# Last attention: heads as pairs in partition halves, scores in 64-row products, one query projection per pair

## The edit

Heads 2p and 2p+1 lie in partitions 0 to 63 and 64 to 127 of the same tiles. A projection gives the queries of both. A score is three 64-row products (high by high, low by high, high by low), and in the second pass a fourth of two rows for the maxima; they are issued in turn for head 0 into one bank and for head 1 into the other. A step is one unit of both heads: five steps a pair, a lead of eight steps. The copy of the queries by GpSimd is gone. The unit that held the last key block of both heads is now one unit for each.

```diff
     HEADS, HD, U = 16, 64, SEQ // P
     PAIRS, QB = HEADS // 2, LOCAL // P
     SCALE = HD ** -0.5
-    ROWS = HD + 2
-    LEAD = 16
+    LEAD = 8
 
     FIRST = (((3, 0, 512, 0),), ((3, 512, 512, 0),), ((2, 256, 512, 0),), ((1, 0, 512, 0),), ((0, 0, 256, 0), (2, 0, 256, 256)))
 
     SECOND = ([((e, 0, 0),) for e in (0, 1)] + [((e, 8 - k, 0), (e, k, HALF * k)) for k in (1, 2, 3) for e in (0, 1)]
-              + [((0, 4, 0), (1, 4, 256))])
-
-    TOGETHER = ((0, 1), (2, 3), (4, 5), (6, 7), (8,))
-    WEIGH_AT = (3, 5, 7, 9, 10)
+              + [((e, 4, 0),) for e in (0, 1)])
+
+    TOGETHER = ((0, 1), (2, 3), (4, 5), (6, 7), (8, 9))
     ADDS = 2 * (U - 1)
-    N1, N2, SLOTS = len(FIRST), len(SECOND), 10
-    LOWS = HEADS * N1
-
-    def unit(i):
-        return i // SLOTS * N2 + i % SLOTS if 0 <= i < PAIRS * SLOTS and i % SLOTS < N2 else None
+    N1, N2, SLOTS = len(FIRST), len(SECOND), len(TOGETHER)
+    STEPS = PAIRS * SLOTS
...
     LAST = PAIRS - 1
-    MAX_AT, TURN_MAX_AT, LOW_MAX_AT = 9 - LEAD, 11 - LEAD, 12 - LEAD
-    SUM_AT, INVERT_AT, CONTEXT_AT, PROJECT_AT = 13, 13, 15, 17
+    MAX_AT, TURN_MAX_AT, LOW_MAX_AT = N1 - 1 - LEAD, N1 - LEAD, N1 - LEAD
+    SUM_AT, INVERT_AT, CONTEXT_AT, PROJECT_AT = 6, 7, 7, 8
...
-        qa, qb = sb("q_high_low", [P, HEADS, LOCAL], F32R), sb("q_high", [P, HEADS, LOCAL], F32R)
-        ka, kb_low = sb("k_high", [P, SEQ], F32R), sb("k_low", [P, SEQ], F32R)
+        q_high, q_low = sb("q_high", [P, PAIRS, LOCAL], F32R), sb("q_low", [P, PAIRS, LOCAL], F32R)
+        key_high, key_low = sb("k_high", [P, SEQ], F32R), sb("k_low", [P, SEQ], F32R)
+        m_rows, units_row = sb("m_rows", [P, 2, LOCAL], F32R), sb("units_row", [P, P], F32R)
...
-                for row, part in ((HD, m_high), (HD + 1, m_low)):
-                    dst = qb[row:row + 1, 2 * p:2 * p + 2, :].rearrange("o h (b q) -> o (h b) q", q=P)
+                if p >= 2:
+                    sp.wait_ge(s_done, (p - 1) * N2)
+                row, at = m_rows[:].ap[0][0], m_rows[:].offset + p % 2 * LOCAL
+                for n, part in enumerate((m_high, m_low)):
+                    dst = bass.AP(m_rows[:].tensor, at + n * row, [[HD * row, 2], [P, QB], [1, P]])
                     sp.dma_start(dst.bitcast(F32), part[:, p % 2, :].bitcast(F32)).then_inc(m_in, 16)
...
-            for n, (t, value) in enumerate(((kb_low[HD:ROWS, :].bitcast(F32), 1.0), (qb[HD:ROWS].bitcast(F32), 0.0), (ones[:], 1.0), (max1[:], -3e38))):
...
-            for h in range(HEADS):
-                pool.wait_ge(q_high, h + 1)
-                nc.gpsimd.tensor_copy(qb[0:HD, h, :], qa[0:HD, h, :]).then_inc(q_copied, 1)
-            pool.wait_ge(q_copied, HEADS)
+            pool.wait_ge(setup, 3)
...
+            def maxima(t, head):
+                h, k, u = t // N1 * 2 + head, t % N1, 2 * t + head
                 dve.wait_ge(p1_done, u + 1)
-                scores = pP[u % 2]
+                scores = pP[head]
...
             for i in range(-LEAD, END):
-                if i + LEAD < LOWS:
-                    maxima(i + LEAD)
+                first = i + LEAD < STEPS
+                if first:
+                    maxima(i + LEAD, 0)
+                if 0 <= i < STEPS:
+                    add_near(2 * i)
+                    add_near(2 * i + 1)
+                if first:
+                    maxima(i + LEAD, 1)
                 if pair_at(i, MAX_AT) is not None:
                     row_maxima(pair_at(i, MAX_AT))
-                if unit(i) is not None:
-                    add_near(unit(i))
                 if pair_at(i, LOW_MAX_AT) is not None:
                     low_maxima(pair_at(i, LOW_MAX_AT))
...
+            for p in range(PAIRS):
+                act.wait_ge(q_done, p + 1)
+                nc.scalar.activation(q_high[:, p, :], pQ[p % 4][:], ACT.Copy, scale=SCALE).then_inc(q_high_in, 1)
...
             for i in range(-LEAD, END):
-                if pair_at(i, TURN_MAX_AT) is not None:
-                    high_maxima(pair_at(i, TURN_MAX_AT))
-                if unit(i) is not None:
-                    exps(unit(i))
                 if pair_at(i, INVERT_AT) is not None and pair_at(i, INVERT_AT) < LAST - 1:
                     logarithm(pair_at(i, INVERT_AT))
                     reciprocal(pair_at(i, INVERT_AT))
+                if pair_at(i, TURN_MAX_AT) is not None:
+                    high_maxima(pair_at(i, TURN_MAX_AT))
+                if 0 <= i < STEPS:
+                    exps(2 * i)
+                    exps(2 * i + 1)
...
         @block.tensor
         def _(pe):
-            def first_pass(u):
-                h, k = u // N1, u % N1
+            def first_pass(t):
+                p, k = t // N1, t % N1
                 if k == 0:
-                    pe.wait_ge(q_ready, h + 1)
-                    pe.wait_ge(q_copied, h + 1)
-                if u >= 2:
-                    pe.wait_ge(p1_max, u - 1)
+                    pe.wait_ge(q_ready, p + 1)
                 for b, key, w, at in FIRST[k]:
-                    queries = slice(b * P, (b + 1) * P)
-                    nc.tensor.matmul(pP[u % 2][:, at:at + w], qa[:, h, queries], ka[:, key:key + w], start=True, stop=False, skip_group_check=True)
-                    ins = nc.tensor.matmul(pP[u % 2][:, at:at + w], qb[0:ROWS, h, queries], kb_low[0:ROWS, key:key + w], start=False, stop=True,
-                                           skip_group_check=True)
-                ins.then_inc(p1_done, 1)
+                    queries, keys = slice(b * P, (b + 1) * P), slice(key, key + w)
+                    last = (b, key, w, at) == FIRST[k][-1]
+                    for n, (q, kk) in enumerate(((q_high, key_high), (q_low, key_high), (q_high, key_low))):
+                        for head in (0, 1):
+                            if n == 0 and at == 0 and t:
+                                pe.wait_ge(p1_max, 2 * t - 1 + head)
+                            rows = slice(head * HD, (head + 1) * HD)
+                            ins = nc.tensor.matmul(pP[head][:, at:at + w], q[rows, p, queries], kk[rows, keys], start=(n == 0), stop=(n == 2),
+                                                   skip_group_check=True)
+                            if last and n == 2:
+                                ins.then_inc(p1_done, 1)
...
-            def second_pass(n):
-                p, s = n // N2, n % N2
-                if s == 0:
+            def second_pass(t):
+                p, group = t // SLOTS, t % SLOTS
+                if group == 0:
                     pe.wait_ge(m_in, 32 * (p + 1))
-                if n >= 2:
-                    pe.wait_ge(e_done, n - 1)
-                for head, kb, at in SECOND[s]:
-                    h, keys, queries = 2 * p + head, slice(kb * P, (kb + 1) * P), slice(kb * HALF, LOCAL)
-                    dst = pS[n % 2][:, at:at + LOCAL - kb * HALF]
-                    nc.tensor.matmul(dst, ka[:, keys], qa[:, h, queries], start=True, stop=False, skip_group_check=True)
-                    ins = nc.tensor.matmul(dst, kb_low[0:ROWS, keys], qb[0:ROWS, h, queries], start=False, stop=True, skip_group_check=True)
-                ins.then_inc(s_done, 1)
+                segments = SECOND[TOGETHER[group][0]]
+                for k, (_, kb, at) in enumerate(segments):
+                    keys, queries = slice(kb * P, (kb + 1) * P), slice(kb * HALF, LOCAL)
+                    for n in range(4):
+                        for head in (0, 1):
+                            if k == 0 and n == 0 and t:
+                                pe.wait_ge(e_done, 2 * t - 1 + head)
+                            rows = slice(head * HD, (head + 1) * HD)
+                            if n == 3:
+                                two = slice(head * HD, head * HD + 2)
+                                stationary, moving = units_row[two, :], m_rows[two, p % 2, queries]
+                            else:
+                                stationary, moving = (key_high, key_high, key_low)[n][rows, keys], (q_high, q_low, q_high)[n][rows, p, queries]
+                            ins = nc.tensor.matmul(pS[head][:, at:at + LOCAL - kb * HALF], stationary, moving, start=(n == 0), stop=(n == 3),
+                                                   skip_group_check=True)
+                            if k == len(segments) - 1 and n == 3:
+                                ins.then_inc(s_done, 1)
 
...
-                for k in range(len(SECOND[units[-1]])):
+                for k in range(len(SECOND[units[0]])):
                     for head in (0, 1):
-                        s = units[head] if len(units) == 2 else units[0]
-                        _, kb, at = SECOND[s][k if len(units) == 2 else head]
-                        if len(units) == 1 and k:
-                            continue
+                        s = units[head]
+                        _, kb, at = SECOND[s][k]
...
-            for h in range(HEADS):
-                if h in (2, 3):
-                    pe.wait_ge(k_ready, h - 1)
```

(93 more changed lines are left out.)

## The computation

```python
# DIM 128, HEADS 16, DIM_HEAD 64, one key and value head for all query heads, n = 1024
q = (x @ Wq).reshape(b, n, HEADS, DIM_HEAD).transpose(0, 2, 1, 3) * scale
kv = x @ Wkv
k, v = (kv[..., :DIM_HEAD], kv[..., DIM_HEAD:])
sim = jnp.einsum('bhid,bjd->bhij', q, k)
...
bias = rel_emb[rp_bucket]          # depends on the distance; constant from 128 on
sim = sim + jnp.transpose(bias, (2, 0, 1))[None] * bias_scale
sim = jnp.where(causal_mask[None, None], -neg, sim)
attn = jax.nn.softmax(sim, axis=-1)
out = jnp.einsum('bhij,bjd->bhid', attn, v)
return out.transpose(0, 2, 1, 3).reshape(b, n, INNER) @ Wout + bout
```

## Baseline

| | |
|---|---|
| median of 3 runs | 991.72 us (987.68 to 994.4) |
| span of the profiled execution, slowest core | 986.0 us (cores 970.0 to 986.0) |
| granted clock of core 0 | 0.849 |
| PE busy, whole span | 774.0 us (78%) |
| 779 to 800 us: PE, DVE, ACT, POOL busy | 19.73, 15.75, 3.48, 1.83 us; clock 0.63 |
| 800 to 930 us: PE, DVE, ACT, POOL busy | 128.48, 73.58, 64.26, 72.02 us; clock 0.96 |

### Its profile

How to read it: one execution, slowest core, us unless ns; L and a number is a source line. 1 busy time by engine, 2 the same in 40 slices (tenths; PEclk the granted TensorE clock), 3 DMA queues, 4 the chain that set the end, 5 groups by cost and what they waited for, 6 DMA issues and landing times. The chain is left out here.

```text
span 986.0 us, 11580 instructions; the slowest of 8 cores (970.0 to 986.0 us)
## 1 busy us (share of the span) xinstructions
PE 774.0 (78%) x3941; PEld 426.6 (43%) x3941; DVE 625.6 (63%) x1288; ACT 478.2 (48%) x712; POOL 358.4 (36%) x268
## 2 busy tenths in 40 slices
PE   2756889998775848898896269995895999999757
PEld 1311334443332548454664112233673466666445
DVE  6885889999667332321643457995865756666364
ACT  2543126678432610448571246992792424645536
POOL 3900129999421000430000014921413325564550
PEclk9859569999887885899897656997897959999969
DMA  4234271440000380000054736201100000000000
GB/s 122 79 110 144 63 148 35 102 105 8 1 0 1 111 158 3 1 0 1 1 172 104 247 121 218 59 7 44 29 1 1 0 1 2 1 2 1 1 1 11
DMA packets 43171, 54.65 MB, mean 55 GB/s; under 512 B 7985, under 2 KB 33075, under 8 KB 42606
## 3 DMA queue, kind: packets, MB, share of 16 engines
q1 hardware_dynamic: 43113, 53.92, 19.9%
HBM read 45.06 MB, written 7.80 MB: 54 GB/s over the span
## 5 line engine op out<-in xcount | busy, mean ns | idle before, releaser
L1336 POOL TENSOR_TENSOR l0aa_e<-l0aa_e,l0aa_et 128x1024 f32<-128x1024 f32 (+1 forms) x53 | 112.4, 2152 | 42.4 <-ACT l0aa_e L1485 42.4
L2466 POOL TENSOR_TENSOR l1b_total<-l1b_total,l1b_e 128x448 f32<-128x448 f32 (+6 forms) x105 | 73.9, 733 | 76.7 <-ACT l1b_e L2607 51.9
L1522 DVE TENSOR_REDUCE l0aa_low<-l0aa_pP 128x8 f32<-128x1024 f32 x72 | 85.8, 1219 | 16.5 <-PE l0aa_pP L1360 15.3
L3120 ACT ACTIVATE l1aa_e<-l1aa_e 128x1536 f32<-128x1536 f32 x48 | 71.1, 1483 | 24.2 <-DVE l1aa_e L3150 14.1
L1485 ACT ACTIVATE l0aa_e<-l0aa_pS 128x512 f32<-128x512 f32 x108 | 60.7, 593 | 24.1 <-PE l0aa_pS L1392 15.2
L128 POOL TENSOR_TENSOR ahead_ln_rstd<-ahead_ln_var_eps,minus_half 128x4 f32<-128x4 f32 x6 | 7.6, 1272 | 177.4 <-DVE ahead_ln_var_eps L77 177.4
L1353 PE MATMUL l0aa_pP<-l0a_ks,l0a_qs 96*128 96x512 bf16 (+1 forms) x192 | 56.3, 407 | 17.0 <-PEq L54 9.4
L3083 PE MATMUL l1aa_pS<-l1a_qs,l1a_ks 72*128 72x512 bf16 (+3 forms) x192 | 47.6, 381 | 27.1 <-DMA l1a_ks<-l1a_kr 20.5
L3152 DVE SCALAR_TENSOR_TENSOR l1aa_e<-l1aa_pS,l1a_ceiling 128x1536 f32<-128x1536 f32 x32 | 54.1, 1750 | 5.6 <-PE l1aa_pS L3083 5.6
L2607 ACT ACTIVATE l1b_e<-l1b_bank 128x512 f32<-128x512 f32 x56 | 33.1, 593 | 45.2 <-DVE l1b_bank L2524 45.0
L1392 PE MATMUL l0aa_pS<-l0a_qs,l0a_ks 128*128 128x512 bf16 (+2 forms) x192 | 47.4, 334 | 6.4 <-ACT l0aa_e L1485 3.6
(11 more groups left out here) (515 smaller groups left out, 1887.8 us busy)
## 6 DMA issues: line engine op xcount, KB each, us to landing
f_wB<-l0f_weights SPq DMA_DIRECT2D x16, 512.0 KB, 6.4
l0aa_et<-l0a_table SPq DMA_DIRECT2D x4, 1536.0 KB, 9.6
l1b_near_q<-n_L_attn_b_near_by_query SPq DMA_DIRECT2D x1, 3072.0 KB, 13.4
l0aa_et<-l0a_table SPq DMA_DIRECT2D x4, 512.0 KB, 11.1
l0a_qs<-l0a_qd SPq DMA_DIRECT2D x16, 96.0 KB
l0a_ks<-l0a_kd SPq DMA_DIRECT2D x16, 96.0 KB
l1a_ceiling<-in_causal_ceiling SPq DMA_DIRECT2D x1, 1536.0 KB, 8.9
l1a_qs<-l1a_qc SPq DMA_DIRECT2D x16, 96.0 KB
```

Source lines behind the costliest of these rows:

```text
L1336: nc.gpsimd.tensor_tensor(es, es, t, ALU.mult).then_inc(multiplied, heads)
L1522: nc.vector.tensor_reduce(low1[:, t, :], pP[TURN[quad, t]][:].rearrange("p (u t) -> p u t", t=P), AX.X, ALU.min).then_inc(p1_low, 1)
L2466: nc.gpsimd.tensor_tensor(rows, rows, e[:, s - 2, at:at + LOCAL - kb * HALF], ALU.add).then_inc(added, 1)
L3120: nc.scalar.activation(es, es, ACT.Exp, scale=1 / ROOT).then_inc(e_done, 1)
```

## On the chip

The kernel now needs 3.0% more time.

The changed kernel takes 1018.82 us (median of 4 runs, 1015.91 to 1045.43) against 989.7 us before (median of 4 runs): ratio 1.0299, 95% interval 1.0255 to 1.0343, so about 29 us slower. Ratios leave out runs in which the cores of one die show a lower clock, as in the highest one here. The slowest core of the profiled execution spans 1015.6 us, before 986.0 us.

A forecast was written before the change was run, and what follows sets the result against it. The last attention's score loop, bound by TensorE, was expected to wait on VectorE through coupled banks: -7 us (projection) + 11 (coupling, eight pairs) + 2 (lead) = +6, to 998 us, between 975 and 1017.

The forecast's parts named there:

- slower as the likeliest way: Whole kernel: slower by over 1% given chance 0.38, within 1% 0.32, faster by over 1% 0.3.
- one term was set to nothing: Second pass of the last attention: four rounds for four products with heads side by side, so no gain or loss.
- Two 64-row products side by side: Score products: two in different row halves likely run together; first pass 3.45 against 4.6 us a pair, second pass unchanged.
- Coupling through the two banks and the logarithm: Score loop: TensorE waits for VectorE; step 3.5 us, pair 17.5 against 16.6, logarithm some 0.5 more; eight pairs about +11 us.
- The delay by the logarithm: Score loop: the logarithm before the exponentials delays each pair once more, some 0.5 us.
- The base: Second pass before the change: 16.6 us per pair of heads, from 797.0 to last issue at 929.5 us.
- The projection of half as many products: Before the first score: eight of sixteen head projections go, 0.86 us each, about 6.9 us saved on the path.
- The lead: Eight steps of lead, emptied by VectorE alone, cost about 2 us more.
- The named strongest way to the other side: Score loop: waits overlap better, TensorE's work stays the bound, 1.15 us a pair gained; with projections 976 us.

## Review

### Why the prediction was wrong

The kernel was forecast at 998 us, 975 to 1017, with slower as the likeliest way; it came out at 1018.8 us, slower by 3.0% (2.6 to 3.4), outside the range. The way was right, and several terms were; one term was set to nothing and is the largest. A pair is two heads of the last attention. The first pass computes their scores for the row maxima, the second pass computes them again with the maxima taken off, and the lead is the eight steps in which the first pass runs alone.

- **Main cause: the two-row product in the second pass.** The prediction said that the second pass takes four rounds for what were four products, "so nothing". In time it went from 5.2 to 7.8 us a pair at full clock, 2.6 of the 3.3 us that a pair lost. The fourth round has 2 rows among rounds of 64, and in the trace neither its weights nor those of the round after it are loaded ahead: in one unit 192-column rounds that otherwise start 0.09 to 0.11 us apart were followed by the 2-row one after 0.20 us and the next 64-row one after 0.29 us more. With only that product made 64 rows tall (62 of them zero), with the same number of products, columns and loads, the second pass took 6.0 us a pair and the whole kernel 0.9974 (0.9939 to 1.0009) of the time before, where the changed kernel takes 1.0299 (1.0255 to 1.0343). That one edit takes back the whole loss, as far as that interval tells. In the second pass it takes back 1.84 of the 2.6 us; the other 0.8 us a pair stay with rounds of equal height, and their cause is open. That the stop goes with the height is shown. The Trainium skill states on its page "TensorEngine Tiling (Array Packing)", section Key Properties, that changing the tiling mode, and not just the tile, drains TensorE. The stops before and behind the 2-row product agree with it, if 2 rows run in another mode than 64; no row of the trace names the mode.

- **The clock added to it, which the prediction left out.** On the slowest core the granted clock was one half (1.2 GHz) from 769.9 to 817.7 us with the change, again for 3.4 us at 869 and for 13.6 us between 930 and 951 us, inside the last pair; before, from 784.3 to 811.6 us and not again in the loop. With the 64-row fourth product it was low from 778.4 to 805.7 us. Just before it fell, TensorE had stood 1.12 us for VectorE; before the change it had stood 1.22 us. Such a wait does not decide it alone: in the kernel before, all eight cores had it (1.20 to 1.22 us), and four of them kept the full clock through lead and loop. Two stretches between marks of a pair (the second ends at the last start of the pass) show the price: 26.6 us (799.56 to 826.13) and, at the end, 29.1 us (929.36 to 958.5) in the changed kernel, against 17.6 and 20.5 us with 64 rows. That is 17.6 us together, of which twice the 2.0 us by which the period fell explain 4. So of the 30.0 us by which the 64-row product shortened the second pass's stretch (170.7 to 140.7), about 16 are the period (2.04 times 8) and about 14 fall in stretches at low clock. Against the kernel before, the period accounts for about 26.6 of the 38.2 us that the stretch grew (3.32 times 8); the other 11.6 go with the clock and the ends of the loop. With the lead filled with unread products the clock held through the lead and the kernel took 1.0179 (1.0123 to 1.0235) of before: about 1.2% came back by the ratios, 5.3 us by the medians. On six of the eight cores the clock then held into the second pass too, but for at most one stretch of 3.4 us; on the two others it was low for another 20.5 us. So the lead's waits bring on most of the early low clock, and what brings it on for the two, and at the end of the loop, is open.

- **Two 64-row products side by side: right.** The 512-column products of both heads stand under one start (855.01 us), and the next two start 0.24 us later (855.25). The first pass did lose a quarter of its rounds, which the prediction counted as a gain of 1.15 us a pair, yet it took 5.8 us a pair instead of 5.3. Waits filled it: in three of the five steps of a pair the second head's first product started 0.24 to 0.67 us behind the first head's, 1.4 us together, as it needs the bank that VectorE empties.

- **Coupling through the two banks and the logarithm: right kind and about the right size.** The forecast put a step (one unit of both heads; five steps a pair) at 3.5 us, a pair at about 18, because both score banks are filled and emptied in one step. With the fourth product of 64 rows, where the unforeseen stop is absent, a pair took 18.4 us. The delay by the logarithm was put at 0.5 us a pair; it showed as a wait of 0.82 us of the transpose of the maxima for ScalarE's logarithm, which reads the same bank; moved one step later, it fell away and a pair took 19.6 instead of 20.4 us. The base was read a little low: 16.6 us a pair before was the stretch from first to last start divided by eight, while the marks at full clock show 17.1.

- **The projection of half as many products: right.** 6.9 us forecast as its gain, 6.4 us measured (from the first projection to the first score 13.4 us before, 7.0 after).

- **The lead: twice the forecast.** Its loss was forecast at 2 us and measured as 4.7 us (17.3 to 22.0). At full clock it is no smaller: the lead took 14.7 to 14.8 us on the four cores that kept the clock before the change, and 19.9 us after it with the lead filled with unread products.

- **A gain that was not seen.** The change also drops a GpSimd memset of 2 partitions by 8192 elements, 6.92 us long, during which VectorE's normalisation stood (7.37 us instead of 1.1). The stage reached its projection 7.2 us sooner; about 6.2 of these are the normalisation itself, and the rest goes with the granted clock, which was low for 10.3 us ahead of the projection before the change and for 3.4 us after it. With that memset put back alone, one core's time from stage start to projection went from 11.1 to 19.4 us, as on that core before the change. There it held a small step just ahead of the normalisation. The Trainium skill, "SBUF — State Buffer", section Who interferes with whom, calls the port pair that GpSimd and VectorE share an exclusive lock held for a whole instruction; the trace agrees for this memset.

The sum by what was measured: -7.2 (start of the stage to the projection) - 6.4 (projection) + 4.7 (lead) + 38.2 (second-pass stretch) + 0.3 (start and end) = +29.6 us between the two profiled executions, 986.0 to 1015.6.

The named strongest way to the other side, a loop bound by TensorE's rounds alone at 976 us, did not occur: even with the 2-row product made 64 rows tall the first pass keeps 5.65 us a pair where 15 rounds of 0.23 us are 3.45.

### What to carry to other kernels

When products of different heights are mixed in one accumulation, count not only rounds but changes of height: pad the short operand with zero rows until all products of a stream have the same height. Here the padded product took a round of 0.12 us like its 64-row neighbours (256 columns), while the 2-row one brought two stops of 0.1 and 0.2 us over such a round. Where a stage fills all its banks and empties them all in one step, read the wait of each kind from the period between two marks at full clock, and look at the granted clock before and after, on every core: short waits of TensorE can cost twice, once as waits and once as a low clock. Long memsets by GpSimd over few partitions belong where VectorE has nothing to do.

### What the runs showed of the hardware

- A product of 2 rows among products of 64 rows: the weights of it and of its successor are loaded only when the product itself starts (872.80 and 873.09 us), where 64-row loads run 0.09 to 0.12 us ahead. Eight such segments a pair cost 1.84 us, 0.23 us each (7.79 less 5.95 us).
- Two f32r products of 64 rows in opposite partition halves and different banks run side by side: one round of 512 columns in 0.23 to 0.24 us, as long as a single 128-row product takes (842.79 to 843.02 us before).
- A 2 x 8192 memset on GpSimd (6.92 us) held a 128 x 4 VectorE operation for 6.84 us, which takes 0.17 us in the changed kernel.
- The granted clock differs between the cores of one execution: before the change, cores 0, 1, 4 and 5 had 24 to 27 us at one half behind the projection and cores 2, 3, 6 and 7 none, and the stretch of the second pass took 131 to 133 us on the former and 126 us on the latter.
- In the lead, at one half of the clock, the rows count TensorE as busy 8.4 to 9.2 of 10 us. These ends are modelled and include each product's drain, so the waits for VectorE of 0.37 to 1.12 us hardly show in them.
